# Proving the guessed spikes of each half once, at the half's end, in a transformer block on eight cores

**Profiler page.** How to read it: one execution, slowest core, us unless ns; L and a number is a source line. 1 busy time by engine, 2 the same in 40 slices (tenths; PEclk the granted TensorE clock), 3 DMA queues, 4 the chain that set the end, 5 groups by cost and what they waited for, 6 DMA issues and landing times.

```text
span 184.2 us, 3175 instructions; the slowest of 8 cores (183.2 to 184.2 us)
## 1 busy us (share of the span) xinstructions
PE 157.1 (85%) x1026; PEld 121.5 (66%) x1026; DVE 141.8 (77%) x563; ACT 69.7 (38%) x194; POOL 27.0 (15%) x59
## 2 busy tenths in 40 slices
PE   7989999999899997784079865599699999999993
PEld 2657589998899983443023433143589968899993
DVE  0788778667599887878999899999996796546663
ACT  3398334332666550617001072110234644444330
POOL 4204475801000003030000300003000002200000
PEclk9999999999999999999657997569999999999999
DMA  6799100000000000000000000000000000000000
GB/s 100 227 337 308 73 2 0 5 0 0 0 4 2 0 4 0 0 2 0 2 0 0 0 4 0 2 0 0 0 0 5 0 0 7 0 28 4 0 0 28
DMA packets 2817, 5.27 MB, mean 29 GB/s; under 512 B 368, under 2 KB 1648, under 8 KB 2672
## 3 DMA queue, kind: packets, MB, share of 16 engines
q1 hardware_dynamic: 2800, 5.06, 9.5%
HBM read 4.80 MB, written 0.26 MB: 27 GB/s over the span
## 4 chain that ended last, share of the span: by engine, by line
PE 51%; DVE 33%; issue 5%; ACT 5%; POOL 3%; POOLq 1%; DVEq 0%; ACTq 0%
PE down_bank L443 14%; DVE seg_v L1279 7%; DVE warm_u L1269 4%; PE up_a L322 3%; PE down_bank L334 3%; PE up_b L322 3%; PE up_b L323 3%; PE up_b L324 3%; PE up_a L323 3%; PE up_a L324 3%; DVE experts_f L1269 3%; PE side L466 3%; PE side L328 2%; DVE hidden L1200 2%; DVE experts_lo L1091 1%
## 5 line engine op out<-in xcount | busy, mean ns | idle before, releaser
L334 PE MATMUL down_bank<-warmer 128*128 128x512 bf16 x117 | 35.1, 447 | 9.5 <-DVE experts_f L1269 8.2
L443 PE MATMUL down_bank<-down_w,hidden 128*128 128x128 f32 x240 | 32.1, 276 | 1.0 <-DVE acc L1220 0.5
L443 PEld LDWEIGHTS down_bank<-down_w,hidden 128*128 128x128 f32 x240 | 29.4, 191 | 1.7 <-issue 1.6
L334 PEld LDWEIGHTS down_bank<-warmer 128*128 128x128 bf16 x117 | 12.4, 110 | 25.4 <-issue 9.2
L730 ACT ACTIVATE silu<-up_a 128x256 f32<-128x256 f32 x32 | 12.3, 385 | 23.9 <-PE up_a L324 19.0
L322 PE MATMUL up_a<-x_hi,experts_lo 128*128 128x256 f32 x56 | 18.9, 337 | 0.9 <-DVE hidden L1200 0.9
L1279 DVE SCALAR_TENSOR_TENSOR seg_v<-warm_u 128x64 f32<-128x64 f32 (+2 forms) x80 | 17.6, 223 | 1.3
L1200 DVE TENSOR_TENSOR hidden<-silu,up_a 128x256 f32<-128x256 f32 x32 | 13.3, 416 | 6.7 <-ACT silu L730 6.7
L322 PE MATMUL up_b<-x_hi,experts_lo 128*128 128x256 f32 x64 | 18.4, 288 | 0.0
L323 PE MATMUL up_b<-x_hi,experts_hi 128*128 128x256 f32 x64 | 18.0, 281 | 0.0
L324 PE MATMUL up_b<-x_lo,experts_hi 128*128 128x256 f32 x64 | 17.9, 280 | 0.0
(11 more groups left out here) (243 smaller groups left out, 297.2 us busy)
## 6 DMA issues: line engine op xcount, KB each, us to landing
experts_f<-in_experts SPq DMA_DIRECT2D x4, 512.0 KB, 10.1
down_w<-in_down SPq DMA_DIRECT2D x1, 1024.0 KB, 12.2
x_tok<-in_x SPq DMA_DIRECT2D x1, 256.0 KB, 3.6
attn_w<-in_attn_w SPq DMA_DIRECT2D x1, 256.0 KB, 5.9
rkvo_w<-in_rkvo SPq DMA_DIRECT2D x1, 256.0 KB, 11.4
lif_w<-in_lif_w SPq DMA_DIRECT2D x1, 256.0 KB, 11.7
lif_f<-in_lif_w SPq DMA_DIRECT2D x1, 256.0 KB, 12.3
out_x<-moe_out SPq DMA_DIRECT2D x2, 128.0 KB, 2.1
```

The costliest lines, as they stand in the source:

```text
L334: mm(bank[:], warmer[:, 0:P], warmer[:], start=True, stop=True)
L443: last = mm(down_bank[:, at * C:(at + 1) * C], hidden[:, e % 2, c, j * P:(j + 1) * P], down_w[:, e, c], start=(c == 0), stop=(c == CHUNKS ...
```

**Starting point.**

| what | value |
|---|---|
| median of 3 runs | 186.15 us (185.93 to 201.15) |
| the profiled execution | 185.97 us |
| its span, first to last instruction | 184.2 us on the slowest core, 183.2 on the fastest |
| TensorE busy | 157.1 us (85%) |
| VectorE busy | 141.8 us (77%) |
| ScalarE, GpSimd busy | 69.7 us, 27.0 us |

**Task.**

```python
x = x + attention(layernorm(x))        # linear attention, 16 heads, conv over tokens
x = x + moe(layernorm(x))              # 8 experts, top 2
x = x + spiking(layernorm(x))
x = x + moe(layernorm(x))              # the same weights again

# spiking(z): R, K, V = z Wr', z Wk', z Wv', then over the 512 tokens
v = v + (x_t - v) * 0.5; s = (v >= 1); v = v * (1 - s)       # lif_step, for R, K and V
h = h * 0.9 + k * v_spike; y = r * h
x1 = layernorm(z + y Wo');  s1 = lif(x1 W1' + b1)            # 512 hidden features
return layernorm(x1 + lif(s1 W2' + b2))
```

**Patch.**

- R, K, V spikes come straight from the guess (`rkv_spikes`, three operations), and with them kv, the gated state and y (`gated_state`, `gated_out`, plain products, as spikes are 1 and not 1/2 now). The keep factor is made by ScalarE (`rkv_keep_of`).
- The proving scans (`rkv_scan`, one layer of R, K, V each) and the compare (`rkv_compare`) are placed elsewhere: for A around the statistics and norm of x1 of A, for B around the norm and the split of A2.
- One count per half covers R, K, V, FFN and output layer. `clear` on ScalarE reads it, branches, and gives `cleared`. x3 of the half and the scans of B wait for `cleared`, and the block product and the last LayerNorm's products wait for no proof.
- The block product of A has a bank of its own and stands ahead of the R, K, V products of B; the FFN input of A stands ahead of the count.
- FFN spikes are written in two parts. `behind(h)` interleaves the FFN scans with those of the output layer; both compares come last.
- In A2 the FFN chain of B gets 4 steps instead of 3 after each gate product and ends after (4, 1), not (3, 1); the check of B moves from expert 4 to 5, the norm statistics to (6, 1). In B1, 5 steps instead of 4.
- `up` waits for silu alone before it overwrites the first bank of a pair.
- The filler products are renumbered.
- The redo path behind the branches now spans the whole half (block product, norms, FFN); it is longer on GpSimd, ScalarE and TensorE.

```diff
             def up(u, e, c):
-                if n >= CHUNKS:
-
-                    pe.wait_ge(s.gated, n - CHUNKS + 1)
+                def bank_free(k):
+                    if n >= CHUNKS:
+                        pe.wait_ge((s.silu_done, s.gated)[k], n - CHUNKS + 1)
...
             def block_out(h):
                 to = of_half[h]
...
+                if h == B:
+                    pe.wait_ge(to.rkv_filled, RKV)
+                block(h, block_bank(h), lambda: pe.wait_ge(to.y_done, 1)).then_inc(to.wo_ps, 1)
...
-            mixture(B1, A1, {(1, 2): lambda: (z_features(A), rkv_products(A))})
+            mixture(B1, A1, {(1, "router"): lambda: z_features(A), (1, 2): lambda: rkv_products(A)})
             add(B1, E - 2)
             down(B1, E - 1)
             pe.wait_ge(of_half[A].rkv_filled, RKV)
             keep_warm(13, side1)
             z_features(B)
-            keep_warm(2)
+            block_out(A)
             rkv_products(B)
+            keep_warm(8)
+            ffn_in(A)
             count_rkv(A)
-            keep_warm(3)
-            block_out(A)
-            keep_warm(10)
-            ffn_in(A)
             pe.wait_ge(of_half[B].chain, scan_steps(WARM_RKV, LONG) - 8)
             keep_warm(18)
-            count_rkv(B)
-            keep_warm(3)
             block_out(B)
+            keep_warm(5)
+            ffn_in(B)
+            ffn_out(A)
+            keep_warm(4)
+            tail(A)
+            redo(A)
             keep_warm(12)
-            ffn_in(B)
-            keep_warm(2)
-            ffn_out(A)
-            count_ffn(A)
-            keep_warm(9)
-            count_out(A)
-            g_tokens(A)
-            keep_warm(3)
-            g_proved(A)
-            keep_warm(20)
             features(A2)
-            keep_warm(3)
-
-            mixture(A2, None, {(4, 1): lambda: ffn_out(B),
-                               5: lambda: counts_and_g(B), (6, 0): lambda: g_proved(B),
+            mixture(A2, None, {5: lambda: (count_rkv(B), ffn_out(B)),
+                               6: lambda: tail(B),
+                               (7, 0): lambda: redo(B),
                                7: lambda: features(B2)})
...
+            def clear(h):
+
+                read_count(h)
+                to = of_half[h]
+                act.wait_ge(s.wrong_read, h + 1)
+                count = act.value_load(wrong_count[0:1, h:h + 1].bitcast(i32))
                 with act.If(count > 0):
...
+                activation(table_sink[:], warmer[:, 0:1], ACT.Copy).then_inc(to.cleared, 1)
...
                         if (e, c) != (1, CHUNKS - 1):
-                            meanwhile(3)
+                            meanwhile(4)
...
+            def behind(h, between=nothing):
+
+                for c in (0, 1):
+                    ffn_scan(h, c)
+                dve.wait_ge(of_half[h].d_filled, 1)
+                guess = st.did(v.tensor_tensor_scan(d_u[:, 0, span(h)], all_half[:], d_in[:, 0, span(h)],
+                                                    d_u[:, 0, HN - 1:HN] if h else 0.0, ALU.mult, ALU.add))
+                ffn_scan(h, 2)
+                st.settle(guess)
+                kept = st.did(v.tensor_scalar(d_keep[:, 0, h * HN + 1:(h + 1) * HN + 1], d_u[:, 0, span(h)], V_TH, HALF,
+                                              ALU.is_lt, ALU.mult))
+                ffn_scan(h, 3)
+                st.settle(kept)
+                scanned = scan(out, h, 0)
+                meanwhile()
+                st.settle(scanned)
+                v.tensor_scalar(d_spike[:, 0, span(h)], d_u[:, 0, span(h)], V_TH, HALF, ALU.is_ge, ALU.mult)\
+                    .then_inc(of_half[h].spiked, 1)
                 between()
...
+                v.tensor_tensor(mismatch[:, RKV + FCH:], d_keep[:, :, h * HN + 1:(h + 1) * HN + 1], d_spike[:, :, span(h)],
+                                ALU.is_equal).then_inc(of_half[h].wrong_found, 1)
+                compare(ffn, h, mismatch[:, RKV:RKV + FCH])
...
             def x3_stats(h):
+                dve.wait_ge(of_half[h].g_scaled, 1)
                 dve.wait_ge(ln_g.has_rstd[h], 1)
+                dve.wait_ge(of_half[h].cleared, 1)
                 dve.wait_ge(of_half[h].x2b_done, 1)
...
             z_stats(B)
-            rkv_check(A, kept_a, lambda: z_norm(B))
+            gated_state(A)
+            z_norm(B)
+            gated_out(A)
+            rkv_scan(A, 0)
+            rkv_scan(A, 1)
             rkv_b = rkv_segments(B, LONG)
-            go_on(rkv_b, 6)
+            x1_stats(A)
+            go_on(rkv_b, 0)
+            rkv_scan(A, 2)
+            go_on(rkv_b, 0)
+            x1_norm(A)
             running.append(rkv_b)
-            x1_stats(A)
-            go_on(rkv_b, 4)
-            x1_norm(A)
-            go_on(rkv_b, 14)
+            rkv_compare(A)
+            go_on(rkv_b, 11)
             ffn_a = ffn_segments(A, LONG)
             alternate(ffn_a, rkv_b)
             go_on(rkv_b)
             running[:] = [ffn_a]
-            rkv_check(B, keeps(rkv, B))
+            rkv_spikes(B)
+            gated_state(B)
+            gated_out(B)
+            go_on(ffn_a, 5)
+            x1_stats(B)
             go_on(ffn_a, 4)
-            x1_stats(B)
-            go_on(ffn_a, 3)
             x1_norm(B)
-            go_on(ffn_a, 14)
+            go_on(ffn_a)
+            running.clear()
+            ffn_spikes(A)
             ffn_b = ffn_segments(B, LONG)
-            running.clear()
-            alternate(ffn_a, ffn_b)
-            go_on(ffn_a)
-            ffn_spikes(A)
-            ffn_check(A, lambda: running.append(ffn_b))
-            meanwhile(8)
-            out_check(A)
-            meanwhile(11)
+            go_on(ffn_b, 3)
+            running.append(ffn_b)
+            behind(A, lambda: meanwhile(1))
+            meanwhile(3)
             g_stats(A)
+            meanwhile(3)
+            x3_stats(A)
+            rkv_scan(B, 0)
+            meanwhile(3)
+            norm_in(A2)
+            rkv_scan(B, 1)
             meanwhile(2)
-            x3_stats(A)
-            meanwhile(4)
-            norm_in(A2)
-            meanwhile(4)
             split_in(A2)
-            meanwhile(6)
+            rkv_scan(B, 2)
+            rkv_compare(B)
+            meanwhile(1)
...
-            mixture(A2, {(3, 1): ffn_b_end, 4: lambda: (ffn_check(B), out_check(B)), 5: lambda: g_stats(B),
-                               6: lambda: x3_stats(B)})
+            mixture(A2, {(4, 1): ffn_b_end,
+                               5: lambda: behind(B),
+                               (6, 1): lambda: (g_stats(B), x3_stats(B))})
```

More of the change, by code:

```diff
@@ L8 @@
 Unit = namedtuple("Unit", "no moe half")
-Layer = namedtuple("Layer", "check x lead u keep spike warm")
+Layer = namedtuple("Layer", "x lead u keep spike warm")
 class Steps:
@@ L496, in mixture @@
                     if e == 1:
+                        beside.get((e, "router"), nothing)()
                         router(u)
@@ L772, in mixture @@
                     if e == 1:
-                        top_weights(u, beside.get((e, CHUNKS), nothing))
+                        top_weights(u, beside.get((e, "router"), nothing), beside.get((e, CHUNKS), nothing))
                         beside.get((e, CHUNKS + 1), nothing)()
@@ L986, in prove_in_front @@
                     gated_sum(h)
[L987 to L997 removed]
+                    pool.drain().then_inc(to.redo_pool, 1)
@@ L1404, in out_check @@
[L1404 to L1415 removed]
+                for c in range(0, FCH, 2):
+                    v.tensor_scalar(f_spike[:, c:c + 2, span(h)].rearrange("p c (s r) -> p c s r", r=LONG),
+                                    f_guess[:, c:c + 2, :, h * count:(h + 1) * count].rearrange("p c r s -> p c s r"),
+                                    V_TH, None, ALU.is_ge).then_inc(of_half[h].spiked, 1)
+                    meanwhile()
```

399 lines of the change are left out of this document (209 added, 190 removed).

**Outcome.** New time over old: 0.9744, so faster.

The changed kernel takes 181.21 us (median of 4 runs, 181.05 to 181.53) where the kernel before takes 186.26 beside it on the same chip. The ratio is 0.9744, with a 95% interval of 0.973 to 0.9757: 2.6% faster. The profiled execution is the longest of the four, 181.53 us with a span of 179.7. The forecast was 182.2 us in a range of 179.0 to 186.2. On the chip of e1 to e4 the cores of one die ran 1 to 2 us longer at a lower granted clock, under the kernel before too, and most runs of e1, e2 and e4 fell further that way, so these three are given by medians alone and read from their traces.

The account below looks back on a forecast made before the run. VectorE was taken to bound the time between the two first and two last expert blocks, TensorE inside them. -0.45 - 8.4 + 5.2 = -3.65 us, with 0.1 in B2, took 185.97 to 182.2 us, range 179.0 to 186.2.

Parts of the forecast that it names:

- start and B1: Start through expert block B1: z's transposes ahead of the router end TensorE's idle wait for ScalarE's copy; -0.45 us.
- A2, transposes to the norm of B2: VectorE's owed work for half B puts the norm at T+33.95 instead of T+28.75; +5.2 us.
- Stage 1: To the first step of A's FFN chain: earlier y and statistics start it at 81.7, not 85.48; -3.8 us.
- Stage 2: To y of half B: 51 paired chain steps, then y ready at 97.9; -3.9 us.
- Stage 3: To A's FFN spikes: 18 fillers delay B's block product to 99.9, leaving only -1.9 of the -3.9 us.
- Stage 4: To A2's transposes: A's checks and norm done earlier, transposes at 121.4 instead of 129.86; -8.4 us.
- rival 4: Branches behind the two proofs each come 1.5 us later, covers vanish, 1.9 us lost: 184.1 us; chance 0.09.
- The sign of missing: Forecast wrong if A2's transposes come after 123, A2's stretch lies outside 32 to 36 us, or A2's clock isn't 1.0.
- rival 3: Slower: TensorE's clock low as A2 begins and kept there by pauses in its first experts; 188.5 us, chance 0.07.
- Rival 1: A2 hands back all of the gain, full debt of 9 us: no change, 185.0 to 186.3 us; chance 0.17.
- rival 2: Middle gains more: earlier clock for the fillers, faster GpSimd rstd, A2 hides one more us; 179.1 us, chance 0.22.
- Rival 5: A guess fails and the long serial path on GpSimd runs, costing tens of us; chance 0.01.

Follow-up runs that it names:

- e1: Changed kernel with z's transposes in B1 put back behind the router on TensorE and ScalarE; 183.76 us, 0.978 of the kernel before by medians.
- e4: Changed kernel with 3 FFN chain steps of B per gate product in A2 instead of 4, the rest behind expert 4; 185.41 us, 0.9868 by medians.
- e2: Changed kernel without the three proving scans of R, K, V of half B and their compare; 181.65 us, 0.9668 of the kernel before by medians.
- experiment 2: Changed kernel with z's transposes in B1 back behind the router, run twice; 183.76 us (0.978) and 182.44 us (0.9771).
- experiment 3: Changed kernel with the block product of A behind the R, K, V products of B on TensorE; 184.05 us, ratio 0.985.
- experiment 5: Changed kernel with GpSimd's redo branch of half A left out; 181.16 us, ratio 0.973.
- the control: The changed kernel unaltered, run again beside other experiments; 181.20 us, ratio 0.9737 to the kernel before.
- experiment 4: Changed kernel without B's R, K, V proving scans and compare (181.65 us), or with 3 chain steps instead of 4 in A2 (185.41 and 184.04 us).
- e7: Changed kernel plus six fillers behind every seventh step of B's R, K, V chain and ten behind A's output products; 180.47 us, ratio 0.9708.
- e12: Changed kernel with 3 FFN chain steps of B instead of 4 in A2, second run; 184.04 us, ratio 0.9851.
- e9: Changed kernel without GpSimd's wait for `cleared` and redo branch of half A; 181.16 us, ratio 0.973.
- e5: Changed kernel with the block product of A moved behind the R, K, V products of B; 184.05 us, ratio 0.985.
- e11: Changed kernel with z's transposes in B1 back behind the router, second run; 182.44 us, ratio 0.9771.

**Why the prediction was right, and where it was not.**

The forecast was 182.2 us, 2.1% below before, with even odds on more than 2%; it came to 181.21, 2.6%. That the products y no longer stand behind their scans and the proof, the heart of the change, was undone by no run; it is read from the rows: y of A ended at 72.82 us and not 76.79, y of B at 96.88 and not 101.78. The sum of the profiled executions, by the prediction's steps (core 7 before, core 5 after):

| step | predicted | measured |
|---|---|---|
| start and B1 (weighing 69.64 to 68.82) | -0.45 | -0.82 |
| stages 1 to 4, to the transposes of A2 | -8.4 | -8.03 (129.86 to 121.01, less the start) |
| A2, transposes to the norm of B2 | +5.2 | +4.69 (28.75 to 33.44) |
| B2 | -0.1, not in the -3.65 but in the 182.2 (185.97 - 3.65 - 0.1) | -0.35 (25.60 to 25.25) |
| span | -3.65 | -4.5 |

- **Start.** The 0.47 us of the wait went, as experiment 2 shows. The 0.82 compares two cores; 0.17 of it lies ahead (the norm of z of A stands at 46.01, 46.18 before), where the cores of one execution differ by 0.8 us and more. Core for core the edits to B1 are worth 0.65 us (experiment 2), 0.2 over the forecast, so the weaker wait or the fifth step, priced at nothing, gave something.
- **Stage 1** was predicted at -3.8 and measured 0.27 more, -4.07. The terms hold: y of A, statistics, two scans in TensorE's time. The allowance of 0.3 us for GpSimd beside scans was right (statistics to chain 6.67 us, 6.38 before): the variance of x1 took 0.50 us beside a scan where it takes 0.22 alone, and VectorE then waited 0.85. The Trainium skill (SBUF — State Buffer, Who interferes with whom) says that a VectorE instruction with two SBUF inputs contends with a GpSimd one that reads SBUF; the trace agrees, and the whole scan that the rule alone would have charged was not lost. What the prediction used without naming it is what made the stage good: it let the block product start at y, which holds only because that product stands ahead of the R, K, V products of B and fills their wait for z (experiment 3).
- **Stage 2** held: 51 pairs from 80.59 to 93.95 are 0.262 us each, and y of B ended at 96.88 (97.45 with the start taken off).
- **Stage 3**, fillers as the lost term: right, TensorE was late and VectorE waited 1.15 us. The size was off: the block product of B started at 98.12 and not at 99.45, since the fillers were released 0.7 us sooner (0.4 of it the start's) and took 6.41 us, not 6.9. So the norm gained 2.9 us, not 1.9. How long the fillers take differs by core (5.48 to 6.74 where all are recorded), so this part was luck.
- **The step that failed is in stage 3 too:** "The FFN input of B is filled 3.65 us after the norm, at 107.1, so no wait." The 3.65, counted from the norm's end, came from a trace in which that stage ran at the high level on every core. With TensorE's pauses moved, it ran at the low level on cores 1, 5 and 6; on core 5 f_steps came 5.12 us after the norm's end (101.86 to 106.98), and VectorE waited 1.17. That took the 1.0 us gained ahead of it back. At the high level the term held (3.72 us and no wait on core 0). What lets the clock fall on one core and not on the next stays open.
- **Stage 4** came to 121.01 against 120.95 predicted, by misses that cancel. The output spikes were 0.7 us early; from them to the norm it took 0.5 more than written, 0.40 of it a wait for GpSimd; and the transposes stand 0.88 us behind the norm's start, not 0.6, as the 12 fillers at the low level end late. The prediction called the branches covered. GpSimd's is, by TensorE's queue and not by VectorE's work (experiment 5), though it came 1.0 us late (rival 4's mechanism), which VectorE saw as 0.40. TensorE's isn't: it releases the fillers that the transposes wait behind, a path that the prediction doesn't have. The Trainium skill (Runtime: NRT & Kernel Launch, Instruction fetch mechanics) speaks of a fetch behind a taken branch. The traces fit it: on the instruction queue q14 they have 10 transfers with the branch and 9 without, and from 116 to 118.5 us the DMA moved 3 GB/s on cores 3 and 4 of the control and 0 without it. That GpSimd's 1.0 us is spent waiting for that transfer isn't shown.
- **A2** gives back 4.7 of 5.2 us. The marks came 0.1 to 0.7 sooner than written: weights at T+8.85 (9.35), the third expert at T+10.0 (10.7), the spikes' end at T+21.7 (21.8), the norm at T+33.44 (33.95). The claim that the scans of R, K, V of B hold the first gate product was tested: without them it comes 1.1 us sooner and A2 is 1.6 us shorter, 0.4 of that by the clock (experiment 4).
- **The sign of missing.** "The forecast is wrong if ... the granted clock in A2 isn't 1.0": it was 0.95 on core 5 and fell to the low level for some us in the first experts, so by that mark the forecast was wrong, and it held all the same. Of two cores of this execution, with 0.85 and 0.98 from 120.49 to 132, one (core 5) took 34.10 us for A2 and the other (core 2) 33.69: the dip cost 0.4, as it did on all cores of the two runs (14 with it took 34.05 to 34.16, two without it 33.69 and 33.72). VectorE is late there, as rival 3 said against itself.
- **Rivals.** Rival 1, no change at all, did not come: A2 gave back 4.7 of the 9 us that it had for it. Only behind the chain's start are gain and debt even. Of rival 2, the fillers' part and A2's half microsecond came true on the fast cores (177.5 us of span), and the slowest core set the time, as was said against it. Rival 3 didn't come; experiment 4 shows the mechanism at work with a pause of 2.2 us. Rival 4 came in part (its own terms give 1.8, not 1.9). Rival 5 didn't come: the output is right and no row of the redo path ran.

**What to carry to other kernels.**

When work is moved off an engine's path, price the products behind the new pause at both levels of the clock and on all cores: the same code ran in 38.4 or 40.5 us on neighbours, and one core is enough to set the time. Fillers in front of a product pay only if the clock is still up when they start (4.06 us for 18, against 5.5 to 6.9); spread them over the pause, and look for the real product that can fill a wait for another engine, as the block product of A did (2.03 us). A cover found for one engine may be another engine's queue: undo the suspected cost before calling it hidden.

**What was not expected of the hardware.**

- The granted clock falls or stays behind pauses of one length on different cores: after 1.8 us of pause it was low on three cores of e7 and high on the other five; after 2.2 us low on two of the four cores of a die in e12. In 24 core traces (the changed kernel twice and e9) the stretch from the chain to the transposes of A2 takes 38.3 to 38.7 or 40.3 to 40.6 us, with nothing between, though the slow cores lose the time at two different places; e4, e5 and e11 have some cores at 39.9 to 40.3.
- On all eight cores of e12 the clock fell behind the pause of 2.2 us exactly where it had dipped in A2's first 12 us (0.86 against 0.99 or 1.00; A2 36.0 to 36.5 us against 34.5 to 34.6). No run tells whether the dip is a cause of the later fall.
- GpSimd idled 2.59 us at "issue" behind a branch around the long redo path, 1.0 us of it with its input there. VectorE waited under 0.5 us for it, and TensorE not at all.
